# Attention of a fused block: values products of two units together, and PSUM banks dealt 5 to 2 instead of 4 to 3

### What is the reference?

```python
xn = layernorm(x)                       # x: 1 x 1024 x 256, float32
fused = xn @ W_attn.T                   # Q, K, V of 16 heads of 16 features
Qf, Kf = ...                            # scaled per head; 8 low features swapped between Q and K
scores = Qf @ Kf.T / sqrt(16)           # causal, 1024 x 1024 for each head
probs = softmax(scores)
attn = (probs @ V) @ W_proj.T
ffn = ...                               # 8 experts, top 2, SwiGLU of 128, weighted sum
out = x + attn + ffn
```

### What was edited?

The values products are issued for two units at a time: after the scores of an even unit n come those of units n - 2 and n - 1, and the last two follow the loop. What hangs on the end of a half (copying it out of PSUM, normalising, weighing and placing it) moves one unit later on ScalarE, VectorE and GpSimd. The row maxima keep two banks in the attention also; the bank that comes free goes to the scores, which have five (2, 3, 4, 6, 7) in groups 0 to 2 and four in the last group, where the output projection needs bank 7. The pieces of the projection after unit 5 each move one unit later.

```diff
@@ -103,8 +103,8 @@
     return n // NATT * sum(map(len, ENTRY_HEADS)) + sum(map(len, ENTRY_HEADS[:n % NATT]))
 
 
-PIECES = [[(0, 0), (0, 1)], [(0, 2)], [(1, 0)], [(1, 1)], [(1, 2), (2, 0)], [(2, 1)], [(2, 2)],
-          [(0, 3), (1, 3)], [(3, 0)], [(3, 1)], [(3, 2)], []]
+PIECES = [[(0, 0), (0, 1)], [(0, 2)], [(1, 0)], [(1, 1)], [(1, 2), (2, 0)], [(2, 1)], [],
+          [(2, 2)], [(0, 3), (1, 3)], [(3, 0)], [(3, 1)], [(3, 2)]]
 
 
 def half_of(n):
@@ -171,13 +171,28 @@
 
     out, last = [], {}
     for n in range(G * NMAX):
-        b = n % 2 if n < IN_MIXTURE else (7, 0, 1)[(n - IN_MIXTURE) % 3]
+        b = n % 2
         out.append((b, last.get(b, -1) + 1))
         last[b] = n
     return out
 
 
 MAX_BANK = max_banks()
+
+
+def score_banks():
+
+
+    out, last = [], {}
+    for s in range(entries_before(G * NATT)):
+        first = entries_before((G - 1) * NATT)
+        b = (2, 3, 4, 6, 7)[s % 5] if s < first else (2, 3, 4, 6)[(s - first) % 4]
+        out.append((b, last.get(b, 0)))
+        last[b] = s + 1
+    return out
+
+
+SCORE_BANK = score_banks()
 
 
 def block_kernel(nc, x, small, w_qk, w_vr, w_pj, w_exp, out):
@@ -250,7 +265,7 @@
         banks = [ctx.enter_context(nc.psum_tensor(f"banks{i}", [P, 2, HALF], F32)) for i in range(4)]
         bank = [banks[i // 2][:, i % 2, :] for i in range(8)]
         GATEB, UPB, MIXB = bank[6], bank[7], bank[2:6]
-        STB, PVB = [bank[i] for i in (2, 3, 4, 6)], bank[5]
+        PVB = bank[5]
         OUTB = [bank[i] for i in (0, 1, 7)]
 
         def out_tile(tt):
@@ -529,10 +544,10 @@
             for n in range(G * NATT):
                 if on_diagonal(n):
                     keep_causal(n)
-                if n >= 3 and (n - 3) % NATT in HALF_ENDS and half_of(n - 3) < 2 * G - 2:
-                    weigh_output(half_of(n - 3))
-                if n >= 5 and (n - 5) % NATT in HALF_ENDS and half_of(n - 5) < 2 * G - 2:
-                    place_output(half_of(n - 5))
+                if n >= 4 and (n - 4) % NATT in HALF_ENDS and half_of(n - 4) < 2 * G - 2:
+                    weigh_output(half_of(n - 4))
+                if n >= 6 and (n - 6) % NATT in HALF_ENDS and half_of(n - 6) < 2 * G - 2:
+                    place_output(half_of(n - 6))
 
 
         def prep_views(u, b):
@@ -640,10 +655,10 @@
                         s = entries_before(n) + e
                         act.wait_ge(st_mm, s + 1)
                         nc.scalar.activation(prob[n % 3][:, heads[0]:heads[-1] + 1, 0:w],
-                                             STB[s % 4][:, 0:len(heads) * w].rearrange("p (h q) -> p h q", h=len(heads)),
+                                             bank[SCORE_BANK[s][0]][:, 0:len(heads) * w].rearrange("p (h q) -> p h q", h=len(heads)),
                                              ACT.Exp, scale=SCORE_SCALE).then_inc(p_done, 1)
-                    if n > 0 and (n - 1) % NATT in HALF_ENDS:
-                        evacuate(n - 1)
+                    if n > 1 and (n - 2) % NATT in HALF_ENDS:
+                        evacuate(n - 2)
             act.wait_ge(proj_mm, 4)
             nc.scalar.activation(xs[:, 6, :], out_tile(6), ACT.Copy).then_inc(out_six, 1)
             act.wait_ge(out_six, 1)
@@ -969,13 +984,13 @@
                     n = g * NATT + i
                     if i and turns(g, i - 1):
                         split_max(g + 1)
-                    if n >= 2 and (n - 2) % NATT in HALF_ENDS:
-                        normalise(half_of(n - 2), maxima)
+                    if n >= 3 and (n - 3) % NATT in HALF_ENDS:
+                        normalise(half_of(n - 3), maxima)
                     else:
                         for gi in maxima:
                             row_max(*gi)
-                    if n >= 4 and (n - 4) % NATT in HALF_ENDS and half_of(n - 4) < 2 * G - 2:
-                        turn_back(half_of(n - 4))
+                    if n >= 5 and (n - 5) % NATT in HALF_ENDS and half_of(n - 5) < 2 * G - 2:
+                        turn_back(half_of(n - 5))
                     if turns(g, i):
                         join_max(g + 1)
                     if g == G - 2 and i >= NATT - 2:
@@ -1126,10 +1141,11 @@
                 s, heads = entries_before(g * NATT + i) + e, ENTRY_HEADS[i][e]
                 if s < GH - 1:
                     pe.wait_ge(mix_done, s + 1)
-                if s >= 4:
-                    pe.wait_ge(p_done, s - 3)
+                b, used = SCORE_BANK[s]
+                if used:
+                    pe.wait_ge(p_done, used)
                 slots = slice(slot(heads[0]), slot(heads[-1]) + 1, 2)
-                nc.tensor.matmul(STB[s % 4][:, 0:len(heads) * w].rearrange("p (h q) -> p h q", h=len(heads)),
+                nc.tensor.matmul(bank[b][:, 0:len(heads) * w].rearrange("p (h q) -> p h q", h=len(heads)),
                                  kst[g % 3][:, heads[0] // 2, kt * P:(kt + 1) * P],
                                  qst[g % 3][:, slots, q0:q0 + w], start=True, stop=True).then_inc(st_mm, 1)
 
@@ -1188,9 +1204,12 @@
                     if g == G - 1:
                         for b, of in PIECES[i]:
                             project(b, [of])
-                    if g or i:
-                        values(*divmod(g * NATT + i - 1, NATT))
-            values(G - 1, NATT - 1)
+                    n = g * NATT + i
+                    if n and n % 2 == 0:
+                        values(*divmod(n - 2, NATT))
+                        values(*divmod(n - 1, NATT))
+            for i in (NATT - 2, NATT - 1):
+                values(G - 1, i)
             pe.wait_ge(mix_added, 4)
             for tt in range(4, TT):
                 nc.tensor.matmul(out_tile(tt), identf[:, :], xs[:, tt, :], start=False, stop=False, skip_group_check=True)
```

### What does the profiler show before the change?

The page is one execution under the profiler, slowest core; times in us unless marked ns, Lnnn a source line. Parts: engine busy times, 40 slices in busy tenths (PEclk is TensorE's granted clock), DMA queues, the critical chain, the costliest instruction groups (busy, mean ns, idle before and its releaser), DMA issues.

```text
span 248.1 us, 4021 instructions
## 1 busy us (share of the span) xinstructions
PE 232.7 (94%) x1355; PEld 157.3 (63%) x1355; DVE 177.5 (72%) x514; ACT 118.0 (48%) x240; POOL 123.4 (50%) x173
## 2 busy tenths in 40 slices
PE   7769999999999999999999999999999999999993
PEld 2339877778888788788745555545554453666542
DVE  2996674587888768988679998899988995117033
ACT  2137853321202212000566666666666578785830
POOL 8168981876898947746142701537005370263100
PEclk9979999999999999999999999999999999999999
DMA  6913039997750799500000003950000000000102
GB/s 187 413 50 159 3 63 208 269 188 128 141 155 4 124 134 141 145 14 0 3 1 0 0 8 46 148 69 1 7 3 0 0 3 7 0 3 24 61 3 86
DMA packets 6990, 18.59 MB, mean 75 GB/s; under 512 B 1708, under 2 KB 2220, under 8 KB 6068
## 3 DMA queue, kind: packets, MB, share of 16 engines
q1 hardware_dynamic: 6376, 17.60, 32.3%
q10 hardware_dynamic: 592, 0.71, 0.9%
HBM read 10.77 MB, written 1.08 MB: 48 GB/s over the span
## 4 chain that ended last, share of the span: by engine, by line
PE 54%; DVE 19%; POOL 7%; ACT 6%; issue 5%; DMA 4%; SPq 4%; DVEq 0%; ACTq 0%
PE banks L1149 12%; PE banks L1078 11%; PE banks L1132 10%; PE banks L1053 9%; DVE banks L844 5%; PE banks L1093 5%; DVE mx L839 4%; ACT prob L642 3%; PE banks L1168 3%; DMA k_stack<-kT_hi 2%; DMA xs<-in_x 2%; PE banks L1035 2%; SPq L334 2%; ACT act_t L620 1%; POOL q_stack L471 1%
## 5 line engine op out<-in xcount | busy, mean ns | idle before, releaser
L642 ACT ACTIVATE prob<-banks 128x512 f32<-128x512 f32 (+2 forms) x160 | 76.9, 560 | 31.0 <-PE banks L1132 30.7
L1053 PE MATMUL banks<-k_stack,q_stack 128*128 128x512 f32 (+3 forms) x192 | 62.3, 355 | 2.0 <-DVE mx L839 1.2
L844 DVE CUSTOM_DVE_ANT_0 banks<-banks,mask_w 128x128 f32<-128x128 f32 (+3 forms) x128 | 59.5, 513 | 4.2 <-PE banks L1053 3.7
L504 POOL TENSOR_SCALAR_AFFINE_SELECT prob<-prob 128x256 f32<-128x256 f32 x64 | 25.3, 406 | 71.5 <-ACT prob L642 70.9
L1132 PE MATMUL banks<-q_stack,k_stack 128*128 128x512 f32 (+2 forms) x160 | 58.5, 404 | 0.0
L1132 PEld LDWEIGHTS banks<-q_stack,k_stack 128*128 128x128 f32 x160 | 28.6, 188 | 31.2 <-ACT prob L642 22.5
L839 DVE TENSOR_REDUCE mx<-banks 128x1 f32<-128x512 f32 x64 | 41.3, 683 | 5.5 <-PE banks L1053 5.4
L1149 PE MATMUL banks<-prob,v_aug 128*32 128x512 f32 (+3 forms) x384 | 40.9, 497 | 1.5 <-ACT prob L642 1.1
L1053 PEld LDWEIGHTS banks<-k_stack,q_stack 128*128 128x128 f32 x192 | 34.8, 188 | 10.8 <-DVE mx L844 3.4
L620 ACT ACTIVATE act_t<-banks 128x512 f32<-128x512 f32 x16 | 9.6, 598 | 46.4 <-PE banks L1078 46.3
L487 POOL TENSOR_TENSOR act_lo<-act_t,act_hi 128x512 fp32r<-128x512 f32 x15 | 19.4, 1291 | 15.6 <-DVE act_hi L827 15.6
(11 more groups left out here) (156 smaller groups left out, 337.3 us busy)
## 6 DMA issues: line engine op xcount, KB each, us to landing
cwb<-cw_scratch SPq DMA_DIRECT2D x16, 256.0 KB, 4.8
eraw<-in_w_exp SPq DMA_DIRECT2D x4, 768.0 KB, 7.5
q_stack<-qT_hi SPq DMA_DIRECT2D x16, 128.0 KB, 4.6
k_stack<-kT_hi SPq DMA_DIRECT2D x16, 128.0 KB, 4.9
xs<-in_x SPq DMA_DIRECT2D x1, 1024.0 KB, 4.9
q_stack<-qT_lo SPq DMA_DIRECT2D x8, 128.0 KB, 4.5
k_stack<-kT_lo SPq DMA_DIRECT2D x8, 128.0 KB, 5.6
xs<-in_x SPq DMA_DIRECT2D x3, 256.0 KB, 5.0
```

Source lines behind the costliest of these rows:

```text
L504: pool.affine_select(out=part, in_=part, compare_op=ALU.is_ge, fill=0.0, base=0, pattern=[[0, 2], [1, P]], channel_multiplier=-1).then_inc ...
L642: nc.scalar.activation(prob[n % 3][:, heads[0]:heads[-1] + 1, 0:w], STB[s % 4][:, 0:len(heads) * w].rearrange("p (h q) -> p h q", h=len(he ...
L844: ins = nc.vector.tensor_tensor_reduce(src, src, mask_w[:, HALF - w:HALF], 1.0, MASKED, ALU.add, ALU.max, mx[g % 2][:, piece, slot(hh), qt ...
L1053: ins = nc.tensor.matmul(max_bank(g, i)[:, j * wc:(j + 1) * wc], qst[g % 3][:, slot(hh), qt * P:(qt + 1) * P], kst[g % 3][:, hh // 2, k0:k ...
```

### How fast was the old version?

| | |
|---|---|
| time, median of 3 runs | 249.54 us (249.46 to 249.88) |
| profiled execution | time 249.83 us, span 248.1 us |
| PE, busy | 232.7 us, 94% of the span |
| DVE, busy | 177.5 us, 72% |
| ACT, busy | 118.0 us, 48% |
| POOL, busy | 123.4 us, 50% |
| chain that ended last | PE 54%, DVE 19%, POOL 7%, ACT 6% |
| busy from 210 to 220 us (fourth group) | PE 10.00, DVE 0.96, ACT 7.52 us |
| busy from 200 to 210 us | PE 9.79, DVE 7.96, ACT 7.82 us |

### Did it help?

Change in run time: +4.3%.

The changed kernel takes 260.21 us (median of 4 runs, 259.8 to 260.47), against 249.5 us before: a ratio of 1.0426, 95% interval [1.0407, 1.0445]. It is slower by 10.7 us. The profiled execution has a span of 258.4 us, 10.3 us over the 248.1 us of before.

What follows compares the result with a forecast made beforehand. TensorE was taken to set the pace, VectorE close behind. Of 7.0 us at most, 4.6 us was counted as used up; 2.3 us less 1 us left about 1.2 us, giving 248.4 us, range 245.5 to 251.8 us.

Steps and rivals of the forecast that it cites:

- The step that failed: Row maxima beside a pair: two banks feed VectorE 1.37 us against 1.98 us for two full products, losing about 0.6 us.
- The offset that was not there: First three groups: 16 pairs' gain of 4.6 us counted as used up by VectorE's holes and waits for free maxima banks.
- way to a slower kernel: First three groups: VectorE becomes the limit, 16 holes of 0.6 us (9.6 us) outweigh 7.0 us; about 252 us; slower: chance 0.35.
- TensorE's way into and out of a values product: TensorE around values products: 0.19 + 0.10 = 0.29 us a passage; pairing removes 24 of 48, 7.0 us at most.
- The 1.2 us at the end: Eight pairs without maxima, end of third group and fourth: 2.3 us gain less 1 us for ScalarE, about 1.2 us kept.
- the 1 us taken off for ScalarE: At the eight pairs without maxima: paired scores wait sooner on ScalarE, busy 7.5 us in ten; 1 us deducted.

### Why was the prediction wrong?

**The main cause.** The kernel is slower by 10.7 us since the maxima of rows have two PSUM banks instead of three in the attention. With that one line changed in the kernel before, products one by one and the freed bank left empty, it took 261.66 us, a ratio of 1.0466 [1.0434, 1.0499]; with the freed bank given to the scores it took 261.88 us. With pairs and three banks of maxima it took 249.32 us, a ratio of 0.9975 [0.9947, 1.0004].

**The step that failed.** The prediction let two banks feed VectorE for two whole reductions, 2 x 0.68 = 1.37 us, and so saw a loss only where two full products stand together (1.98 us), 0.6 us at each. But TensorE can write a third row score only once the first bank is read. With two banks VectorE had one left to read when a product of full width started, at the pair as at a single product, where it then stood for 0.90 us. In the changed kernel a pair started at 149.88 us, VectorE read until about 150.74 us, 0.86 us and not 1.37, and the next bank was there to read only at 152.50 us, 2.62 us after the start and not 1.98. So VectorE stood for 1.75 us. Before, with three banks, two reductions were still ahead when a product started. So the loss is there at single products as well: a full unit (four scores, four row scores and one product, all of 512 columns) took 3.66 us with two banks and 3.05 us with three. And the row scores stand in TensorE's own order ahead of the scores and the product, so TensorE was held to VectorE's pace (0.64 to 0.78 us between row scores, not 0.46) in stretches where it had set the pace itself.

**The offset that was not there.** The prediction took the loss to be about as large as the pairs' gain of 4.6 us in the first three groups, and called them even. That was not worked out: it put no price on the waits for a free bank, and only 4 of its 16 pairs are two products of full width (1.85 us in the changed kernel). The other 12 are two products of unequal width and take about 1.22 us, less than the 1.37 us that it gave to two reductions. So its holes come to 4 x 0.6 = 2.4 us, where its way to a slower kernel had 9.6 us. What the lost bank costs is read between the transposes of the maxima, of which TensorE writes one for each group. In the two stretches of a whole group of attention (group 1 to 2, and 2 to 3) it cost 4.7 us each with single products (31.3 to 36.0 us) and 4.5 us each with pairs (31.2 to 35.7 us); in the stretch from group 0 to 1 it was 2.4 and 2.6 us.

**What pairs save.** The prediction put TensorE's way into and out of a values product at 0.29 us, and one such way saved by each pair. The size was about right, in part by luck: the 0.19 us into the product was read behind a row score of 384 columns, and behind one of 512 it is 0.10 us (150.54 to 150.87 us, 0.33 us, against 0.23 us to the next scores), but a full pair also takes 1.85 us and not 1.98. The busy time of the values products fell from 40.9 to 36.1 us. But with three banks and full reductions the pairs saved 0.1 us in each of the two stretches of a whole group (31.2 against 31.3 us), where TensorE's weight loads for row scores then waited 5.8 us for VectorE instead of 1.7; with 1.2 us saved in the stretch ahead of them and 0.4 us lost in the last, the time was the same within the noise (249.32 against 249.44 us). With reductions over half the columns, the paired kernel went down to 28.0 us a group. That the gain is used up where VectorE has maxima to find was right for pairing; it was wrong for the two banks.

**The 1.2 us at the end.** For the eight pairs without maxima beside them the prediction kept 1.2 of 2.3 us. The stretch from the last transpose to the last project matmuls went from 38.09 to 38.06 us, so nothing was kept. The waits of the changed kernel there are 0.50 us for the maxima of group 3 to arrive by DMA (its first scores now come ahead of two products), 0.33 us for a half to be copied out, and about 1.0 us in three units whose scores stood for ScalarE to empty a bank (1.29, 1.29 and 1.54 us for four scores of full width that take 1.03 us): 1.9 us together. So the 1 us taken off for ScalarE has its size, and the other two waits were not in the sum. That they are what used up the gain is read from the trace; no run removed them. With pairs and the banks of before the stretch took 38.49 us without the wait for that DMA: there the eight scores of two units behind the first pair took 3.06 us instead of 2 x 1.03, and 1.7 us of their weight loads' waits are put down to ScalarE.

**The way to slower** was seen, with VectorE's holes as its reason, but only at the pairs, and at 252 us. Measured were 260.2 us. A smaller part has another reason: the end of a half comes one unit later, VectorE stands at it, and the row scores behind it wait 1.2 us at the starts of groups 1 and 2. With the maxima ahead of the normalising the changed kernel took 257.9 us. It takes two banks and the later end together: with two banks and single products TensorE stood no longer than 0.38 us ahead of any row score of the attention, and with three banks and pairs no longer than 0.16 us.

**The fifth score bank** gave nothing (single products, two banks of maxima: 261.88 us with it, 261.66 us without). In the third stretch the weight loads of the scores waited 3.8 us for ScalarE with it and 3.8 us without, and TensorE's matmuls stood for VectorE's maxima. The Trainium skill (Perfetto Trace Analysis, Matmul Optimizations) asks that all 8 PSUM banks be used for more parallelism. These two runs show no gain from it for the scores: what counted was which stream had the bank. The same page (Optimizing Tensor Performance, Matmuls) has independent groups of matmuls rotate through banks so that VectorE's or ScalarE's reading overlaps the next matmuls. The trace agrees, with a number of banks to it: two left VectorE idle for 0.90 us at a single product and three for 0.63 us, and the same full unit took 0.61 us less with three.

### What carries over to other kernels?

Before taking a buffer from a producer and consumer in lockstep, count what the consumer has left at the moment the producer turns to something else: with two buffers it is one, not two. A buffer is worth most where the producer's wait stands, in program order, ahead of the work that sets the pace. And a saving on the busiest engine may show only as far as the second busiest leaves room: here pairs were worth 0.1 us a group beside a VectorE busy for 27.6 of 31.2 us, and a paired group took 28.0 us once VectorE was at 20.5 us. How much of that the pairs gave is a rough estimate: with single products the weight loads of the row scores stood 1.7 us a group for VectorE, so shorter reductions alone might have brought their 31.3 to about 29.6 us, and some 1.6 us would be the pairs'.

### What was not expected?

The bank count cost nearly the same with a light VectorE: 3.8 us a group with reductions over half the columns, 4.5 us with full ones, though VectorE's busy time had fallen by a quarter. So the loss isn't VectorE's rate alone. Part of the 3.8 us is the end of a half again: with two banks a row score stood there nearly as long as with full columns, and with three banks no such wait is in the trace.

```profile
187.79 0.50 PE L1069 MATMUL banks<-k_stack,q_stack 128*128 128x512 f32 x1 [1.15 <-DVE mx L854]
```

The rest was not taken apart by a run. A bank also has time in which nobody reads it: on the changed kernel's timeline a row score started at 152.07 us and its reduction at 152.50 us, 0.43 us later. And a row score that had to wait delays the matmul behind it as well: from one that had waited to the next scores it was 0.33 us (153.31 to 153.64), and 0.23 us otherwise (152.07 to 152.30). In the first case the weight load of those scores started 0.10 us after the row score (153.41 us), in the second together with it (152.07 us).
